# Decoder layer on one core: attention in sets of four heads walked group by group, second norms of later groups inside attention steps, decay product in split parts

## What was changed

A set is now four heads (`QUADS`, `HQ`), and its 16 steps take all four heads of group 0, then of group 1, and so on. The prologue takes group 0 to its normalised input and all groups through the first norm; the rest of groups 1 to 3 (running sums of groups 2 and 3, the turn of the sums, the second norm, the turn of the normed input) stands inside the steps of the first set, one group ahead. The input and the decay matrix are each split into a high and a low part, and their product is three products of parts; the bias is added for two tiles at a time. The chunk of the matrix that is zero is no longer computed by scans. Even steps do values, odd steps the output projection. Routing of groups 0 and 1 stands in the steps of the last set. `VISITS = STEPS // 2`. Several buffers now share memory (the input with `x2`, expert buffers with attention weights), and loads are put in another order.

```diff
-STEPS = 2 * G
+QUADS, HQ = 4, 4
+STEPS = G * HQ
...
 (TensorE)
             def attend_decay(g):
-                pe.wait_ge(ld_xT[g], 16)
-                for t in range(TG * g, TG * (g + 1)):
-                    ps = PREP_PS[g][t % TG // 2][:, cols(t % 2, D)]
-                    for c in range(KD):
-                        nc.tensor.matmul(ps, xT_sb[:, c, cols(t)], wsum[:, c, :], start=c == 0, stop=False)
-                    for part in range(2):
-                        mm = nc.tensor.matmul(ps, ones[:], bias_part[part][:], start=False, stop=part == 1)
...
+                pe.wait_ge(x_lo, g + 1)
+                for half in range(2):
+                    for part in range(2):
+                        nc.tensor.matmul(PREP_PS[g][half][:], ones[:], bias_part[part][:].rearrange("o r n -> o (r n)"),
+                                         start=part == 0, stop=False, skip_group_check=True)
+                    for t in range(TG * g + 2 * half, TG * g + 2 * half + 2):
+                        mm = split_matmul(PREP_PS[g][half][:, cols(t % 2, D)],
+                                          [(lambda a, c=c: x_part[a][:, c, cols(t)], lambda m, c=c: w_part[m][:, c, :])
+                                           for c in range(KD)], first=False, last=True, skip_group_check=True)
+                    mm.then_inc(xw_done, 1)
...
             attend_decay(0)
             attend_decay(1)
-            turn_sums(0)
+            for half in range(2):
+                turn_sums(0, half, PREP_PS[0][half])
             attend_decay(2)
-            turn_sums(1)
             attend_decay(3)
-            for g in range(2, G):
-                turn_input(g - 2)
-                turn_sums(g)
-            turn_input(G - 2)
+            pe.wait_ge(xn_ready, TG)
+            for c in range(KD):
+                turn_normed(0, c, PREP_PS[0][c])
...
 (TensorE, attention step)
+                g, h = j // HQ, j % HQ
+                ahead = first and g + 1 < G
...
+                project(j, 0, Q_PS, [1]).then_inc(q_done, 1)
+                if ahead and h == 1:
+                    pe.wait_ge(x_scanned, 2 * g + 3)
+                    turn_sums(g + 1, 1, R_PS)
+                if ahead and h == 3:
+                    pe.wait_ge(h_lo, KD * (g + 1) + 1)
+                    turn_normed(g + 1, 1, R_PS)
...
+                if h % 2 == 0:
+                    values(i, j, first)
+                elif not first or j >= 3:
+                    project_out(i, j)
...
+                if ahead and h == 0:
+                    if g == 0:
+                        pe.wait_ge(x1_ready, TG * G)
+                    turn_sums(g + 1, 0, R_PS)
+                if ahead and h == 2:
+                    pe.wait_ge(xn_ready, TG * (g + 2))
+                    pe.wait_ge(x_scanned, 2 * g + 4)
+                    turn_normed(g + 1, 0, R_PS)
...
 (ScalarE, before its first attention step)
+            for c in range(KD):
+                high(0, 0, c, PREP_PS[0][c])
+            square_root(ROOTS[1, 3], 3, TG)
+            first_norm(3)
+            square_context(2)
+            square_context(3)
...
 (VectorE)
+            for half in range(2):
+                running_sums(0, half)
+            first_sum(0)
+            running_sums(1, 0)
+            first_scale(0)
+            first_sum(1)
+            for half in range(2):
+                second_sum(0, half, PREP_PS[0][half])
+            second_moments(0)
+            first_scale(1)
+            first_sum(2)
+            second_scale(0)
+            running_sums(1, 1)
+            first_scale(2)
+            for c in range(KD):
+                low(0, 0, c, PREP_PS[0][c])
+            first_sum(3)
+            first_scale(3)
...
 (VectorE, attention step)
+                if ahead and h == 1:
+                    second_sum(g + 1, 0, R_PS)
...
+                if ahead and h == 2:
+                    second_scale(g + 1)
...
+                if ahead and h == 1:
+                    second_sum(g + 1, 1, R_PS)
+                    second_moments(g + 1)
+                if ahead and h == 3:
+                    low(0, g + 1, 1, R_PS)
+                if first and g < 2 and h in (0, 2):
+                    running_sums(g + 2, h // 2)
```

More of the change, by code:

```diff
@@ L23 @@
 JB = 5
-JB_EARLY = 3
 BODIES = CT // JB
@@ L94, in decoder_layer @@
             ones = sb("ones", [1, P], F32R, first)
             dv = sb("dv", [P, 2], at=first)
[L97 to L129, removed]
+        with ExitStack() as late:
+            raw_m = sb("raw_m", [P, JB, WT], at=late)
+            wm = [sb("wm_hi", [P, JB, WT], F32R, late), sb("wm_lo", [P, JB, WT], F32R, late)]
+            with ExitStack() as second:
+                v_sb = sb("v_sb", [P, 2, TG, 2 * HD], at=second)
+                qT = sb("qT", [P, N], at=second)
+                kT = sb("kT", [P, N], at=second)
+                pT = sb("pT", [P, N], at=second)
+                oT = [sb("oT_hi", [P, 2, N], F32R, second), sb("oT_lo", [P, 2, N], F32R, second)]
+                prob = sb("prob", [P, TG, S], at=second)
+                rowmax = sb("rowmax", [P, TG], at=second)
+                nbias = sb("nbias", [P, TG], at=second)
+                rowsum = sb("rowsum", [P, TG], at=second)
+                rinv = sb("rinv", [P, TG], at=second)
+            with ExitStack() as third:
+                hh = [sb("hh_hi", [P, 2, N], F32R, third), sb("hh_lo", [P, 2, N], F32R, third)]
+                weight = [sb(f"weight{r}", [P, N], at=third) for r in range(RING)]
@@ L241, in _ @@
             sp.dma_start(band[:], bands).then_inc(ld_decay, 16)
-            sp.dma_start(w1_row[:], row_bcast(aw[1], D)).then_inc(ld_decay, 16)
+            load_group(x_in, xT, ld_xT, 0)
             load_group(ctx_sb, ctxT, ld_ctx, 0)
-            load_group(xT_sb, xT, ld_xT, 0)
+            for r in range(2):
+                sp.dma_start(bias_row[:, r], bias.rearrange("(o n) -> o n", o=1)).then_inc(ld_bias, 16)
+            load_group(x_in, xT, ld_xT, 1)
             sp.dma_start(ident[:], ident_in).then_inc(ld_small, 16)
+            load_group(x_in, xT, ld_xT, 2)
@@ L246, in _ @@
+            load_group(x_in, xT, ld_xT, 3)
+            load_group(ctx_sb, ctxT, ld_ctx, 1)
             sp.dma_start(mask[:], mask_in).then_inc(ld_small, 16)
[L247 to L253, removed]
@@ L267, in _ @@
-            sp.dma_start(raw_m[:], w_moe[0]).then_inc(ld_moe, 16)
+            load_qk(0, 2)
+            load_v(0, 1)
+            load_qk(0, 3)
+            load_o(0, 0)
+            load_o(0, 1)
+            load_group(ctx_sb, ctxT, ld_ctx, 2)
+            load_group(ctx_sb, ctxT, ld_ctx, 3)
             sp.dma_start(gate_raw[:], gateT).then_inc(ld_gate, 16)
-            with sp.Fori(0, PAIRS - 1) as i:
+            with sp.Fori(0, QUADS - 1) as i:
                 sp.wait_ge(qk_ready[0], i + 1)
@@ L271, in _ @@
                 load_qk(i + 1, 0)
[L272 to L277, removed]
+                sp.wait_ge(v_ready[0], i + 1)
+                load_v(i + 1, 0)
+                for h in (1, 2):
+                    sp.wait_ge(qk_ready[h], i + 1)
+                    load_qk(i + 1, h)
+                sp.wait_ge(v_ready[1], i + 1)
@@ L278, in load_weights @@
+                load_v(i + 1, 1)
+                sp.wait_ge(qk_ready[3], i + 1)
+                load_qk(i + 1, 3)
+                for p in range(2):
+                    sp.wait_ge(o_ready[p], i + 1)
+                    load_o(i + 1, p)
+            sp.wait_ge(run_T, 2 * G)
+            sp.dma_start(raw_m[:], w_moe[0]).then_inc(ld_moe, 16)
             def load_weights(i, s):
@@ L353, in turn_normed @@
                 mm.then_inc(xn_T, 1)
-            def turn_input(g):
-                pe.wait_ge(xn_ready, TG * (g + 1))
-                for c in range(KD):
-                    turn_normed(g, c, PREP_PS[g][c])
-            pe.wait_ge(w_ready, KD)
-            pe.wait_ge(ld_small, 16 * 2)
+            pe.wait_ge(w_lo, KD)
             pe.wait_ge(bias_ready, 3)
@@ L472, in _, with turn_stream @@
-            for j in range(STEPS):
-                attention_step(0, j, True)
-                if j == 0:
-                    turn_input(G - 1)
-            with pe.Fori(1, PAIRS - 1) as i:
-                for j in range(STEPS):
-                    attention_step(i, j, False)
-            def turn_stream(g, c, ps, free=None):
+            def turn_stream(g, c, free=None):
                 pe.wait_ge(xn_ready, NT + TG * (g + 1))
@@ L507, in turn_weights, with route_middle, attention_step @@
                 mm.then_inc(cw_T, 1)
+            def route_middle(j):
+                if j in (9, 13):
+                    g = (j - 9) // HQ
+                    turn_stream(g, 0, (cwT_ready, g) if g else None)
+                if j in (11, 15):
+                    turn_logits((j - 11) // HQ)
+            def attention_step(i, j, first, last=False):
+                n = STEPS * i + j
+                g, h = j // HQ, j % HQ
+                ahead = first and g + 1 < G
```

(222 more changed lines are left out.)

494 lines of the change are left out of this document (234 added, 260 removed).

## The program it belongs to

```python
x = layernorm(x + (x @ (Wr + Wc) + bias))          # Wr, Wc: 256x256, upper triangular decay
x = layernorm(x + x * running_sum(ctx * ctx))      # over the tokens, decay per head
h = rmsnorm(x) * ln1_w
q, k, v = h @ wq, h @ wk, h @ wv
a = softmax(causal(q @ k.T / sqrt(128))) @ v @ wo
y = x + a
t = rmsnorm(y) * ln2_w
y = y + experts(t, top 6 of 16) + shared(t)
x = layernorm(x + y)
```

## Where the time went without the edit

| what | value |
|---|---|
| median of 3 runs (lowest to highest) | 1023.77 us (1023.76 to 1028.58) |
| the profiled execution | 1023.15 us, span 1021.4 us |
| TensorE busy | 985.5 us, 96% |
| VectorE, ScalarE, GpSimd busy | 606.2, 410.9, 165.3 us |
| TensorE in the chain that ended last | 90% |

### One profiled run, no edit

How to read it: one execution, slowest core, us unless ns; L and a number is a source line. 1 busy time by engine, 2 the same in 40 slices (tenths; PEclk the granted TensorE clock), 3 DMA queues, 4 the chain that set the end, 5 groups by cost and what they waited for, 6 DMA issues and landing times.

```text
span 1021.4 us, 16952 instructions
## 1 busy us (share of the span) xinstructions
PE 985.5 (96%) x6232; PEld 873.9 (86%) x6232; DVE 606.2 (59%) x1729; ACT 410.9 (40%) x1060; POOL 165.3 (16%) x136
## 2 busy tenths in 40 slices
PE   5969999999999999999999999999999999999996
PEld 3658999999999999999999888888888888888875
DVE  5665655556565565665656666565555555555566
ACT  2377533343342424434345555432242243233233
POOL 0002212122121221212113220120030020011000
PEclk9979999999999999999999999999999999999998
DMA  8000000000000000000000020141132124124112
GB/s 303 22 11 16 16 22 21 11 21 11 20 21 10 21 21 10 21 10 10 1 2 1 23 99 23 43 140 63 63 117 83 62 62 143 63 64 142 62 42 94
DMA packets 25036, 50.78 MB, mean 50 GB/s; under 512 B 4193, under 2 KB 6626, under 8 KB 24226
## 3 DMA queue, kind: packets, MB, share of 16 engines
q1 hardware_dynamic: 24994, 50.24, 15.1%
HBM read 47.99 MB, written 2.23 MB: 49 GB/s over the span
## 4 chain that ended last, share of the span: by engine, by line
PE 90%; DVE 6%; ACT 2%; issue 1%; DMA 0%; SPq 0%; POOL 0%; DVEq 0%; ACTq 0%
PE bank L320 72%; PE bank L388 6%; PE bank L469 5%; PE bank L395 3%; PE bank L333 2%; DVE stats L901 1%; PE bank L335 1%; DVE hid L1135 1%; DVE hh_lo L1139 1%; DVE gated L1125 1%; ACT hh_hi L765 1%; DMA w_row<-in_aw 0%; DVE hT_lo L958 0%; DVE xs L944 0%; PE bank L352 0%
## 5 line engine op out<-in xcount | busy, mean ns | idle before, releaser
L662 ACT ACTIVATE prob<-prob,nbias 128x128 f32<-128x128 f32 x256 | 99.7, 391 | 190.3 <-DVE nbias L1007 190.2
L320 PE MATMUL bank<-hT_hi,wm_hi 128*128 128x512 f32 x400 | 158.7, 397 | 1.1 <-ACT silu L751 1.1
L320 PE MATMUL bank<-hT_lo,wm_hi 128*128 128x512 f32 x400 | 157.5, 394 | 0.0
L320 PE MATMUL bank<-hT_hi,wm_lo 128*128 128x512 f32 x400 | 157.4, 393 | 0.0
L765 ACT ACTIVATE hh_hi<-hid 128x512 fp32r<-128x512 f32 x88 | 55.6, 631 | 205.9 <-DVE hid L1135 205.9
L817 POOL TENSOR_TENSOR prob<-prob,rinv 128x512 f32<-128x512 f32 x64 | 66.7, 1042 | 383.3 <-DVE rinv L1019 383.3
L1125 DVE TENSOR_TENSOR gated<-bank,silu 128x512 f32<-128x512 f32 x100 | 68.9, 689 | 91.0 <-PE bank L320 79.1
L320 PE MATMUL bank<-wm_hi,hh_hi 128*128 128x256 f32 x400 | 114.1, 285 | 3.5 <-DVE hh_lo L1139 3.4
L320 PE MATMUL bank<-wm_hi,hh_lo 128*128 128x256 f32 x400 | 112.9, 282 | 0.0
L320 PE MATMUL bank<-wm_lo,hh_hi 128*128 128x256 f32 x400 | 112.7, 282 | 0.0
L320 PE MATMUL bank<-hT_hi,w_qk_hi 128*128 128x512 f32 x256 | 111.1, 434 | 0.0
(11 more groups left out here) (137 smaller groups left out, 2155.4 us busy)
## 6 DMA issues: line engine op xcount, KB each, us to landing
raw_m<-in_w_moe SPq DMA_DIRECT2D x6, 1920.0 KB, 8.5
weight<-cw_rows SPq DMA_DIRECT2D x80, 128.0 KB, 3.0
raw_qk<-in_w_att SPq DMA_DIRECT2D x16, 256.0 KB, 3.1
weight<-cw_rows SPq DMA_DIRECT2D x16, 224.0 KB, 3.0
weight<-cw_rows SPq DMA_DIRECT2D x16, 192.0 KB, 2.9
weight<-cw_rows SPq DMA_DIRECT2D x16, 160.0 KB, 2.7
ctx_sb<-in_ctxT SPq DMA_DIRECT2D x4, 512.0 KB, 8.1
xT_sb<-in_xT SPq DMA_DIRECT2D x4, 512.0 KB, 8.6
```

Source lines behind the costliest of these rows:

```text
L320: mm = nc.tensor.matmul(out_ap, stat(a), mov(b), start=first and n == 0, stop=last and n == total - 1, **kw)
L662: ins = nc.scalar.activation(prob[:, b, :], prob[:, b, :], ACT.Exp, bias=nbias[:, b:b + 1], scale=SCALE, accum_out=rowsum[:, b:b + 1])
```

## Timing with the edit

The edit cost 2.3% of the run time.

The changed kernel takes 1050.42 us (median of 4 runs, 1050.04 to 1052.36) against 1026.17 us of the kernel before, measured beside it; the ratio is 1.0231, 95% interval 1.0178 to 1.0283. It is slower by about 2.3%. From run to run the kernel before takes about 1023, 1028 or 1032 us at the same granted clock (0.99), which is why its median is 1026.17 us here and 1023.77 us further up. The profiled execution of the changed kernel took 1052.36 us (span 1050.6 us).

A forecast was written before the change was run, and what follows sets the result against it. TensorE was taken as the bound, almost never idle once attention runs. First projection near 44 us plus waits of 5, turns of 8 and waits of 5 us made 62 against 69 us, gaining 7: 1017 us, range 1008 to 1028.

The forecast's parts named there:

- What counts is how soon attention reaches that state, and what is lost in its first set.: From the first attention steps to the end, TensorE almost never idles (45.00 of 45.00 us busy); its work is only reordered.
- The strongest way to the other side, 1030 us.: Norms overfill the first 12 steps, each losing over 1 us; moved routing adds last-set waits: about 1030 us; slower given 0.13.
- The split decay product saves about 12 us of TensorE.: Prologue: a tile with bias takes about 0.9 us against 1.06 + 0.43 us, early tiles shrink alike; 16 tiles save 12 us.
- The first projection near 44 us: Prologue: one group instead of four must pass the second norm, so the first projection comes near 44 us.
- 18 us given back in the first set: First set: about 5 us of waits in two steps, 8 us for turns of groups 1 to 3, about 5 us on VectorE.
- 7 us gained: Whole kernel: attention ends as if run without gaps from 62 us, against about 69 us before.
- From the second set on, no loss.: After the first set: TensorE stays almost without idle time to the end, and the expert steps stay bound by TensorE.

## Afterwards

### Why the prediction was wrong

The forecast was 1017 us (1008 to 1028), faster; measured were 1050.42 us. The main cause is the routing of the second norm's groups inside the last set of attention: with that routing taken out, and all else of the change kept, the kernel took 1023.16 us, 27.3 us less. The links of that routing (squares, root, scale, turn, split, logits, weights of a group) stand in the queues of ScalarE and VectorE before their inputs are ready; each queue works in order, so attention's own work behind them (above all VectorE's copy of the turned probabilities) is late. TensorE then idles 19.31 of 120 us there, at a mean granted clock of 0.90. That it is the waits and not the added work was shown for group 0, 6.2 us of the loss; for the other groups it is read from the traces.

- *"What counts is how soon attention reaches that state, and what is lost in its first set."* This is the step that failed. It took TensorE as busy without gaps from the second set to the end, because it was so before, and put the waits of the last set at nothing in its sum; measured, that set took 144.5 us from its first to its last copy of k, and 116.7 us without the routing. TensorE had been busy there because routing then stood behind the last step and among the expert steps. The diff moves it into steps whose queues had no slack at those places; each link should have been followed from engine to engine, and the sum prices waits for the first set alone.
- *The strongest way to the other side, 1030 us.* It named waits from the moved routing, but as an addition to losses of the first set, and too small. Measured, group 0's links cost 6.0 us, group 1's 10.4 us and the start of group 2's 10.9 us. For group 0 it is the wait and not the work: with its links spread over steps 6 to 15, each where its input is ready, the kernel took 1022.96 us in place of 1029.17 us.
- *What it left out, the clock.* The gaps of the last set come with falls of the granted clock: mean 0.90 in 485 to 605 us, 0.99 without the routing. Over the whole span TensorE was busy 11.6 us longer than without the routing, beside 18.6 us more of idle time. No run changed the clock by itself, so this share is read and not shown.
- *The split decay product saves about 12 us of TensorE.* The size was about right and the reason was not. Twelve of the sixteen tiles took 28.7 us of the chain before and 17.5 us without the routing in the last set, but 17.9 us with float32 products in place of the split ones, and the kernel then took 1023.11 us against 1023.16 us. At full pace a split tile with its bias took 1.14 us, where 0.9 us were taken. Most of the saving is that the slow pace of the early tiles (2.73 us a tile where later ones took 1.49 us) held for eight tiles before, and for the first four and the first two tiles in these two kernels; why is open. Part of the product is hidden behind norms on ScalarE and VectorE.
- *The first projection near 44 us, 18 us given back in the first set, 7 us gained.* About right. The first projection came at 46.6 us (64.5 us before), the first copy of k 18.3 us earlier. At the 17th step 2.6 us of lead were left, with 24 more matmuls of values and output projection behind it (24 take 2.85 us in the chain): about 5 us. In the kernel without routing in the last set, whose first set is the same, the lead there was 4.7 us.
- *From the second set on, no loss.* One more was missed: the step in which TensorE goes from the second set to the third took 10.2 us where its neighbours take 7.7 to 7.9 us, and 12.1 us in the kernel without routing in the last set (below). So that kernel ends only 0.24% below before (0.9954 to 0.9999; by medians 1023.16 against 1023.66 us) despite its earlier start.

### What to carry to other kernels

Work moved into the gaps of a full pipeline is free only if each of its links finds its input ready: list, for every in-order queue, what stands right behind the link, and ask which engine will wait if the link has to. Where a chain goes from engine to engine, give each hop a step of its own, or its wait becomes the wait of everything behind (for one group's chain this took the cost from 6.0 us to nothing). A stretch that was 100% busy before is so by the order it had, not by nature. And time saved on one engine of a prologue is worth nothing as far as that engine then waits for another: here TensorE, its early products done, waited 1.77 us for a norm on ScalarE.

### What the hardware showed

**A longer loop body brings instruction traffic.** With 16 attention steps in the loop body in place of 8, DMA queue q8, kind instruction, moves data all through the loop. The DMA queues in 190 to 300 us, of the kernel before and then of the changed kernel with the routing taken out of the last set:

```profile
q1 hardware_dynamic: 1152, 2.10, 5.6%
```

```profile
q1 hardware_dynamic: 657, 1.18, 3.5%
q8 instruction: 7, 0.11, 0.4%
q14 instruction: 3, 0.02, 0.1%
```

Before there is no instruction traffic in this stretch. In the changed kernel as it stands TensorE idles 2.1 us at 308 us, where the loop goes back to its start, and the wait has no releaser (300 to 316 us):

```profile
PE bank L339 <- issue: 2.1, 1, 2.1
```

The step takes 10.2 us there (12.1 us in the kernel without the routing, where the granted clock is 0.50 in 309 to 312 us, behind the gap); the loop of before has no such gap. The Trainium skill, "Runtime: NRT & Kernel Launch", section "Instruction fetch mechanics", says that a taken branch whose target is not in the window of instructions held makes the engine wait for a fetch. The traces agree, with the 2.1 us, in the long body; that this is the cause was not tested by a run.

**Some operations of VectorE stand still while GpSimd works.** In the prologue of the changed kernel a sum of 128x128 elements for the decay matrix took 3.61 us, from 9.00 to 12.61 us, where one of 128x256 took 0.43 us before; GpSimd split the bias and the input from 8.89 to 12.44 us. In the third attention step operations on eight numbers a partition took 1.03 to 1.22 us in place of 0.18 us, while GpSimd normalised probabilities and split weights from 67.06 to 70.57 us. In the last set the same chain for group 2, on four numbers a partition, took 1.05 to 1.23 us an operation while GpSimd worked from 592.69 to 598.68 us; it stands ahead of the copy of probabilities for which TensorE then waited 3.7 us. So a part of that group's 10.9 us may be this, and no run separates it. Not every operation is held: two statistics of 256 columns took 0.73 us together from 61.65 us, with GpSimd at work from 61.32 to 62.60 us. From the chain of waits of the changed kernel:

```profile
67.10 1.03 DVE var L1032
...
68.15 1.22 DVE var L1033
...
70.63 0.18 DVE rstd L1035
...
596.27 1.19 DVE rstd L1035
```

The Trainium skill, "SBUF — State Buffer", section "Who interferes with whom", says that the two engines share a pair of ports under an exclusive lock. The trace agrees: the long sum of the prologue ends 0.17 us after GpSimd's operation, and the three slow operations around 67 to 71 us each end within 0.04 us after one of GpSimd's.
